# Two transformer layers on one core: q and k of layer 2 projected straight into transposed form

**Profiler page.** How to read it: one execution, slowest core, us unless ns; L and a number is a source line. 1 busy time by engine, 2 the same in 40 slices (tenths; PEclk the granted TensorE clock), 3 DMA queues, 4 the chain that set the end, 5 groups by cost and what they waited for, 6 DMA issues and landing times.

```text
span 1532.8 us, 32317 instructions
## 1 busy us (share of the span) xinstructions
PE 1464.1 (96%) x9184; PEld 1281.3 (84%) x9184; DVE 1261.6 (82%) x2878; ACT 867.4 (57%) x2329; POOL 593.7 (39%) x634
## 2 busy tenths in 40 slices
PE   5999999999999999998899999999999999999886
PEld 4888888888888887887788888888888888888775
DVE  6787667766677669999888889998888899998788
ACT  4665666656666556655454555555555455546864
POOL 3333333233333235555533333333333335443454
PEclk8999999999999999999999999999999999999999
DMA  4112211111111121222111121112111211110011
GB/s 138 63 64 74 69 59 57 55 68 68 49 67 55 68 89 64 87 68 75 63 55 68 68 82 68 62 54 82 69 55 68 82 69 69 49 55 27 2 35 62
DMA packets 57584, 98.99 MB, mean 65 GB/s; under 512 B 6736, under 2 KB 13264, under 8 KB 57552
## 3 DMA queue, kind: packets, MB, share of 16 engines
q1 hardware_dynamic: 57408, 98.55, 18.5%
q10 hardware_dynamic: 144, 0.07, 0.0%
HBM read 28.33 MB, written 4.19 MB: 21 GB/s over the span
## 4 chain that ended last, share of the span: by engine, by line
PE 75%; DVE 12%; issue 6%; ACT 4%; POOL 2%; DMA 1%; ACTq 0%; DVEq 0%; SPq 0%; POOLq 0%
PE ps_proj L1538 29%; PE ps_y L1617 10%; PE ps_s L1572 10%; PE ps_tr L1555 7%; PE ps_o L1604 6%; PE ps_tr L1591 5%; PE ps_o L1606 5%; DVE qk L959 1%; DVE rot_b L951 1%; DVE probs L977 1%; DVE scratch L941 1%; PE ps_s L1578 1%; ACT rot_b L841 1%; DMA y<-in_weights 1%; DVE neg_max L964 1%
## 5 line engine op out<-in xcount | busy, mean ns | idle before, releaser
L413 POOL TENSOR_TENSOR rot_a<-scratch,rope_sb 128x512 f32<-128x512 f32 x128 | 184.1, 1440 | 248.7 <-DVE scratch L941 127.1
L601 ACT ACTIVATE probs<-ps_s,neg_max 128x256 f32<-128x256 f32 (+1 forms) x512 | 224.4, 449 | 52.4 <-DVE neg_max L968 34.4
L1538 PE MATMUL ps_proj<-w_high,xq_high 128*128 (+1 forms) x504 | 217.3, 431 | 0.0
L1538 PE MATMUL ps_proj<-w_high,xq_low 128*128 (+1 forms) x504 | 199.4, 396 | 0.0
L1538 PE MATMUL ps_proj<-w_low,xq_high 128*128 (+1 forms) x504 | 197.8, 393 | 0.0
L977 DVE TENSOR_SCALAR probs<-probs,inv_sum 128x256 f32<-128x256 f32 (+1 forms) x512 | 173.9, 382 | 9.1
L402 POOL TENSOR_TENSOR meansq<-sumsq,eps_sum 128x4 f32<-128x4 f32 x128 | 28.0, 218 | 382.7 <-DVE sumsq L922 382.7
L1617 PE MATMUL ps_y<-w_high,oT_high 128*128 (+1 forms) x512 | 158.1, 309 | 10.3 <-DVE oT_low L989 8.1
L1572 PE MATMUL ps_s<-qkT_high 128*128 128x256 f32 (+1 forms) x512 | 161.0, 315 | 5.6 <-ACT probs L601 2.9
L1604 PE MATMUL ps_o<-probsT,v 128*128 128x256 f32 x512 | 154.2, 383 | 1.0 <-ACT probsT L585 0.6
L1555 PE MATMUL ps_tr<-ident_sb,qk 128*128 128x128 f32 x1024 | 145.7, 276 | 7.0 <-DVE qk L1295 3.4
(11 more groups left out here) (188 smaller groups left out, 3982.1 us busy)
## 6 DMA issues: line engine op xcount, KB each, us to landing
w_stage<-in_weights SPq DMA_DIRECT2D x64, 256.0 KB, 2.6
xq_high<-xT_high SPq DMA_DIRECT2D x63, 256.0 KB, 2.3
xq_low<-xT_low SPq DMA_DIRECT2D x63, 256.0 KB, 2.4
xv_high<-xT_high SPq DMA_DIRECT2D x63, 256.0 KB, 2.3
xv_low<-xT_low SPq DMA_DIRECT2D x63, 256.0 KB, 2.4
res<-in_x SPq DMA_DIRECT2D x14, 256.0 KB, 2.8
bias_sb<-in_bias_qk SPq DMA_DIRECT2D x4, 512.0 KB, 3.6
x_dram<-res SPq DMA_DIRECT2D x8, 256.0 KB, 2.0
```

Of the source, the lines that this page charges most:

```text
L413: pool.tensor_tensor(rot_a[:, i % 2].rearrange("p (h d) -> p h d", h=GH), scratch[:, i % 2].rearrange("p (h d) -> p h d", h=GH), cos, ALU. ...
L601: last = act.activation(probs[:, h, t, 0:n], ps_s[h % 2][:, t * T:t * T + n], ACT.Exp, bias=neg_max[:, h, t:t + 1], accum_out=row_sum[:, h ...
L1538: last = pe.matmul(dst[:], src[a][:, c, t * P:(t + 1) * P], w_cols(base, 2 * m + c, 0, GW, w), start=(n == 0), stop=(n == 5))
```

**Old kernel.**

- median of three executions: 1533.69 us (1533.12 to 1533.77)
- profiled execution, span from first to last instruction: 1532.8 us, its mean granted TensorE clock 0.993
- TensorE (PE) busy: 1464.1 us, 96% of the span
- VectorE (DVE) busy: 1261.6 us, 82%
- ScalarE (ACT) busy: 867.4 us, 57%
- GpSimd (POOL) busy: 593.7 us, 39%
- on the chain that ended last: PE 75%, DVE 12%, unexplained issue time 6%, ACT 4%

**Reference program.**

```python
def _rotate_half(x):
    x1, x2 = jnp.split(x, 2, axis=-1)
    return jnp.concatenate((-x2, x1), axis=-1)

q = (h @ wq + bq).reshape(b, s, H, HD).transpose(0, 2, 1, 3)
k = (h @ wk + bk).reshape(b, s, H, HD).transpose(0, 2, 1, 3)
...
q = q * cos + _rotate_half(q) * sin
k = k * cos + _rotate_half(k) * sin
scores = jnp.einsum('bhqd,bhkd->bhqk', q, k) / math.sqrt(HD)
```

**Patch.** In layer 2 the weights of a head become the stationary operand and the tokens the moving one, so that q and k arrive in PSUM with the head's features on the partitions. Each projection of four heads and 128 tokens, six matmuls of 512 columns, becomes one of two heads and 256 tokens, twelve matmuls of 256 columns. ScalarE adds the bias, now one value per partition, and scales q by 1/sqrt(128). The swap of the halves is now one between partitions: two transfers from SBUF to SBUF for each of the four tiles of a unit. GpSimd multiplies the swapped tile by sin, VectorE the plain one by cos, and VectorE adds. ScalarE writes the high part and GpSimd the low part. The 16 transposes of a unit go, and the tables of cos, sin and bias are transposed once at the start. The order of work on all engines is changed; `unit_2` stands for the variants.

```diff
-            def load_bias(g):
-                if g:
-                    sp.wait_ge(qk_biased, 4 * g * NB)
-                    sp.wait_ge(bias_in, 16 * g)
-                sp.dma_start(bias_sb[:], bias_qk[g:g + 1, :].rearrange("g c -> (g c)").partition_broadcast(P)).then_inc(bias_in, 16)
+            def swap_halves(V, i):
+                sp.wait_ge(qk_biased, 4 * (V - UL) + i + 1)
+                for half in range(2):
+                    lo, hi = half * (P // 2), (1 - half) * (P // 2)
+                    sp.dma_start(qk_swapped_sb[i % 2][lo:lo + P // 2], qk_biased_sb[i % 2][hi:hi + P // 2]).then_inc(swap_in[i % 2], 16)
...
+                if layer == 1:
+                    swap_halves(V, 0)
+                    swap_halves(V, 1)
                 if x1 is not None:
                     store_x1(x1)
+                if layer == 1:
+                    swap_halves(V, 2)
+                    swap_halves(V, 3)
                 if not (isinstance(V, int) and V == 2 * UL - 1):
                     sp.wait_ge(proj_done, 6 * V + 4)
                     if xT_count is not None:
                         sp.wait_ge(xT_ready, xT_count)
                     load_xq(V + 1)
...
-            def rotate_a(V, i):
+            def rotate_b(V, i):
                 n = 4 * (V - UL) + i
-                pool.wait_ge(qk_biased, n + 1)
+                pool.wait_ge(swap_in[i % 2], 64 * (V - UL) + 32 * (i // 2) + 32)
                 if not isinstance(V, int) or V > UL or i >= 2:
-                    pool.wait_ge(qk_ready, 4 * V + i - 1)
-                cos = rope_sb[:, 0, i % 2].unsqueeze(1).to_broadcast([P, GH, D])
-                pool.tensor_tensor(rot_a[:, i % 2].rearrange("p (h d) -> p h d", h=GH),
-                                   scratch[:, i % 2].rearrange("p (h d) -> p h d", h=GH), cos,
-                                   ALU.mult).then_inc(rot_a_done, 1)
-            def qk_part(V, i, layer):
-                rms_power(V, i) if layer == 0 else rotate_a(V, i)
+                    pool.wait_ge(rot_done, n - 1)
+                sin = rope_sb[:, 1].unsqueeze(1).to_broadcast([P, 2, T])
+                pool.tensor_tensor(rot_b[:, i % 2].rearrange("p (h t) -> p h t", h=2),
+                                   qk_swapped_sb[i % 2].rearrange("p (h t) -> p h t", h=2), sin,
+                                   ALU.mult).then_inc(rot_b_done, 1)
+            def low_qkT(V, j):
+                pool.wait_ge(qkT_high_done, 4 * V + j + 1)
+                pool.tensor_tensor(qkT_of(1, j % 2, j // 2), scratch[:, j % 2],
+                                   qkT_of(0, j % 2, j // 2).bitcast(F32), ALU.subtract).then_inc(qkT_low_done, 1)
...
+            def unit_2(U):
+                V = U + 1
+                split_high(U)
+                split_low(U)
+                rotate_b(V, 0)
+                rotate_b(V, 1)
+                low_qkT(V, 0)
+                low_qkT(V, 1)
+                rotate_b(V, 2)
+                rotate_b(V, 3)
+                low_qkT(V, 2)
+                low_qkT(V, 3)
...
+            def add_bias(V, i, heads):
+                which, pair = i % 2, i // 2
+                n = 4 * (V - UL) + i
+                act.wait_ge(proj_done, 6 * V + i + 1)
+                if isinstance(V, int) and V == UL and i < 2:
+                    act.wait_ge(tr_done, transposes_before(V - 1, 0) + 4)
+                if not isinstance(V, int) or V > UL or i >= 2:
+                    act.wait_ge(rot_b_done, n - 1)
+                    act.wait_ge(rot_a_done, n - 1)
+                for hh in range(2):
+                    head = bass.ds(heads + 2 * pair + hh, 1)
+                    last = act.activation(qk_biased_sb[i % 2][:, hh * T:(hh + 1) * T], ps_proj[i % 2][:, hh * T:(hh + 1) * T],
+                                          ACT.Identity, bias=bias_sb[:, which, head] if which else bias_q_sb[:, head],
+                                          scale=1.0 if which else float(D) ** -0.5)
+                last.then_inc(qk_biased, 1)
+            def high_qkT(V, j):
+                pair = j // 2
+                act.wait_ge(rot_done, 4 * (V - UL) + j + 1)
+                act.wait_ge(s_done, 4 * (V - 1) + 2 * pair + 2)
+                act.activation(qkT_of(0, j % 2, pair), scratch[:, j % 2], ACT.Copy).then_inc(qkT_high_done, 1)
...
+            def unit_2(U):
+                V = U + 1
+                heads, heads_v = first_head(act, U), first_head(act, V)
+                exp_head(U, 0, 1)
+                exp_head(U, 1, 1)
+                add_bias(V, 0, heads_v)
+                exp_head(U, 2, 1)
+                add_bias(V, 1, heads_v)
+                copy_probsT(U, 0, 1)
+                copy_probsT(U, 1, 1)
+                exp_head(U, 3, 1)
+                o_high(U, 0, 1, heads)
+                high_qkT(V, 0)
+                add_bias(V, 2, heads_v)
+                copy_probsT(U, 2, 1)
+                high_qkT(V, 1)
+                add_bias(V, 3, heads_v)
+                copy_probsT(U, 3, 1)
+                o_high(U, 1, 1, heads)
+                high_qkT(V, 2)
+                copy_v(U, 0, V)
+                high_qkT(V, 3)
+                copy_v(U, 1, V)
...
-            def add_bias(V, i):
-                n = 4 * (V - UL) + i
-                dve.wait_ge(proj_done, 6 * V + i + 1)
-                if i >= 2:
-                    dve.wait_ge(rot_a_done, n - 1)
-                    dve.wait_ge(rot_b_done, n - 1)
-                if isinstance(V, int) and V % NB == 0 and i == 0:
-                    dve.wait_ge(bias_in, 16 * ((V - UL) // NB + 1))
-                bias = bias_sb[:, (i // 2) * GW:(i // 2 + 1) * GW]
-                dve.tensor_tensor(scratch[:, i % 2], ps_proj[i % 2][:], bias, ALU.add).then_inc(qk_biased, 1)
-            def rotate_b(V, i):
+            def rotate_a(V, i):
                 n = 4 * (V - UL) + i
                 dve.wait_ge(qk_biased, n + 1)
                 if not isinstance(V, int) or V > UL or i >= 2:
-                    dve.wait_ge(qk_ready, 4 * V + i - 1)
-                swapped = scratch[:, i % 2].rearrange("p (h s d) -> p h s d", h=GH, s=2)[:, :, ::-1, :]
-                sin = rope_sb[:, 1, i % 2].rearrange("p (s d) -> p s d", s=2).unsqueeze(1).to_broadcast([P, GH, 2, D // 2])
-                dve.tensor_tensor(rot_b[:, i % 2].rearrange("p (h s d) -> p h s d", h=GH, s=2), swapped, sin,
-                                  ALU.mult).then_inc(rot_b_done, 1)
+                    dve.wait_ge(rot_done, n - 1)
+                cos = rope_sb[:, 0].unsqueeze(1).to_broadcast([P, 2, T])
+                dve.tensor_tensor(rot_a[:, i % 2].rearrange("p (h t) -> p h t", h=2),
+                                  qk_biased_sb[i % 2].rearrange("p (h t) -> p h t", h=2), cos,
+                                  ALU.mult).then_inc(rot_a_done, 1)
             def rotate_sum(V, i):
                 n = 4 * (V - UL) + i
                 dve.wait_ge(rot_a_done, n + 1)
                 dve.wait_ge(rot_b_done, n + 1)
-                dve.wait_ge(tr_done, 8 * V - (5 if i < 2 else 4))
-                dve.tensor_tensor(qk[:, i], rot_a[:, i % 2], rot_b[:, i % 2], ALU.add).then_inc(qk_ready, 1)
+                dve.wait_ge(qkT_low_done, 4 * V + i - 1)
+                dve.tensor_tensor(scratch[:, i % 2], rot_a[:, i % 2], rot_b[:, i % 2], ALU.add).then_inc(rot_done, 1)
...
             def unit_2(U):
                 V = U + 1
                 heads = first_head(dve, U)
-                low_qkT(U, 0, 1)
-                low_qkT(U, 1, 1)
-                add_bias(V, 0)
-                low_qkT(U, 2, 1)
                 row_max(U, 0, 1)
-                low_qkT(U, 3, 1)
                 row_max(U, 1, 1)
                 normalise(U, 0, 1)
-                rotate_b(V, 0)
                 normalise(U, 1, 1)
                 row_max(U, 2, 1)
-                add_bias(V, 1)
-                add_bias(V, 2)
+                rotate_a(V, 0)
+                normalise(U, 2, 1)
+                rotate_a(V, 1)
                 row_max(U, 3, 1)
-                rotate_b(V, 1)
-                normalise(U, 2, 1)
+                rotate_sum(V, 0)
                 normalise(U, 3, 1)
-                rotate_sum(V, 0)
                 o_low(U, 0, 1, heads)
-                rotate_b(V, 2)
-                add_bias(V, 3)
                 rotate_sum(V, 1)
+                rotate_a(V, 2)
+                rotate_a(V, 3)
+                o_low(U, 1, 1, heads)
                 rotate_sum(V, 2)
-                o_low(U, 1, 1, heads)
-                rotate_b(V, 3)
                 rotate_sum(V, 3)
                 add_y(U)
...
+            def project_T(i, base):
+                which, pair = i % 2, i // 2
+                for hh in range(2):
+                    n = 0
+                    for c in range(NE):
+                        for a, w in PASSES:
+                            lo = base + (2 * which + c) * GW + (2 * pair + hh) * D
```

(203 more changed lines are left out.)

313 lines of the change are left out of this document (137 added, 176 removed).

**Effect.** Run time went up by 5.3%.

The changed kernel takes 1614.28 us (1613.69 to 1614.83) against 1533.73 us: a ratio of 1.0526, with a 95% interval of 1.0513 to 1.0539. It is slower by 80.5 us. The profiled execution took 1614.83 us and spans 1613.0 us.

A forecast was written before the change was run, and what follows sets the result against it. The prediction took TensorE to bound layer 2. From 1533.7 us it took 52 us for freed TensorE work, added 16 us of new waits and 1.5 us of table transposes, giving about 1499 us, range 1478 to 1528 us.

The forecast's parts named there:

- TensorE is the limit of layer 2: In layer 2 before the change, TensorE is the limit: busy 298.80 of 300 us at the full granted clock.
- The change frees 1.62 us of TensorE a unit: Layer 2: dropping 16 transposes saves 1.74 us, smaller projection matmuls cost 0.12 us; 52 us over 32 units.
- New waits of TensorE, 0.5 us a unit: Layer 2: bias and high-part steps ahead of ScalarE's probability copies make TensorE wait, an estimated 16 us in all.
- strongest way to the other side: ScalarE's list, fed late, delays probability copies over 2.5 us a unit; unit 21 us, about 1561 us; slower: chance 0.12.
- the rival: The slower case: late-fed ScalarE holds back probability copies over 2.5 us a unit, about 1561 us; chance of slower 0.12.
- GpSimd gets four more steps and still fits: Layer 2: GpSimd, busy 109.82 of 300 us before, takes four more steps of 1.39 us a unit and still fits.
- The swap transfers as a danger: Layer 2: swap transfers, with GpSimd's slow steps, could feed ScalarE's list late; part of the case of about 1561 us.
- The table transposes at the start, 1.5 us: At the kernel's start, transposing the tables costs a microsecond or two, entered in the sum as 1.5 us.

**Why the prediction was wrong.**

The forecast was 1499 us, by a sum of 52 us saved and 16 us of new waits. The kernel took 1614.28 us. The main cause: the rotary work of the next unit reaches ScalarE late, through GpSimd and VectorE, and ScalarE's fixed list has it ahead of the copies of the transposed probabilities that TensorE needs now. TensorE waits 31.3 us in 300 us for these copies. With only the copies of heads 2 and 3 moved ahead, the kernel took 1539.23 us; with only GpSimd's eight rotary steps of a unit (products with sin and low parts) cut to 64 of 512 columns, 1510.44 us; with both, 1480.01 us. Either one alone takes away nearly all of the loss or more, and only both together bring TensorE back to its limit. The narrow steps leave most of the rotary work undone, so they show a cause and not a kernel to use: the fastest one with the whole computation, with the copies moved ahead, is still 0.4% slower than the kernel before.

- *TensorE is the limit of layer 2.* That was right for the kernel before (298.80 of 300 us) and is right again with both cures (297.31). It is not so for the changed kernel (267.32).
- *The change frees 1.62 us of TensorE a unit.* That was right: with both cures the transposes save 1.75 us a unit and the projections cost 0.16 more, 1.59 in all. The unit fell by only 0.97 us, from 20.16 to 19.19, since TensorE loses 0.64 us at the product with v even there. By the traces the whole kernel gains 54.6 us with both cures, close to the 52 us of this term, but by luck: only 22 of them come from the 23 plain units, and the rest from the hand-over between the layers and the last units, where VectorE had been nearly full (132.78 of 140 us), and of which the forecast had no term.
- *New waits of TensorE, 0.5 us a unit.* This is the step that failed. They are 2.4 us a unit, 31.3 us in about 13 units. The 0.5 was an estimate with no row behind it. The forecast named the place, ScalarE's list, and gave it as its strongest way to the other side, 1561 us, with a chance of 0.12 for slower; but it judged by busy shares. ScalarE is busy 175.85 of 300 us and still late: it stood idle 21.7 us in 300 for rotary sums with the copies behind them, and the high part and the bias that it makes there (0.63 and 0.82 us in one such wait) come on top. The hold-up of over 2.5 us that the rival named is about what was measured; its unit of 21 us was too short (23.29), as it left out, among others, the lower clock.
- *GpSimd gets four more steps and still fits.* It fits by its sum (174.72 of 300 us) and is too slow by its place. Before, GpSimd's product was needed by the transposes of the next unit; now its product with sin lies ahead of sum, high part, bias and copy of the unit that runs. And it holds up its neighbour: VectorE's rotary sum went from 683 to 1197 ns, and was back at 682 ns with GpSimd's steps cut to 64 columns. The Trainium skill says in "SBUF — State Buffer", section "SBUF: two separate sides", that VectorE and GpSimd share a pair of ports which one instruction holds to its end, also where VectorE's operation has two inputs from SBUF and GpSimd's reads SBUF. The trace agrees: the rotary sum has two such inputs, while the low part of the attention output, which reads PSUM, took 477 ns before and 478 ns after. The kernel before held a possible sign of it: there VectorE's product with sin took 860 ns beside GpSimd's of 1386 ns.
- *The swap transfers as a danger.* They were named among the causes that could feed ScalarE late. Without them the changed kernel took 1607.91 us, and with the copies first 1541.43 us without them against 1539.23 with them. Leaving them out is no cure, though each takes about 2.3 us to land. VectorE's product with cos took longer without them (1067 ns in place of 817, and with the copies first 1483 in place of 836), so what the transfers cost by themselves stays open.
- *A cost that the forecast left out.* After a wait of 1.51 us TensorE ran 3.4 us at half its clock, and twelve matmuls took up to 2.56 us in place of 1.41. Over 300 us the granted clock was 0.94, at most 18 us or 1.4 us a unit. With the copies first it was 1.00, and also with only GpSimd's steps cut, where TensorE's longest wait for a copy was 0.9 us.
- *The table transposes at the start, 1.5 us.* No run shows this cost: VectorE's first addition to y starts at 52.9 us before and at 51.5 us after.

What stays open: how much of GpSimd's part is the length of its own steps, and how much the stretching of VectorE's. A kernel with one and without the other was not tried. Nor was a kernel with GpSimd's steps cut and no transfers; with the steps cut alone GpSimd stood idle 67.5 us in 300 for the transfers.

**What to carry to other kernels.**

When work moves to an engine with time to spare, look at where it lands in that engine's list, not at its share: an entry whose input is late holds up every entry behind it, and an engine at 59% can bind a full one. Put what the limiting engine needs now ahead of what the next unit needs later, and look for a second cause when one cure brings back the loss but not the gain: here it took both to keep TensorE as full as before. Two-input work on GpSimd also has to be charged to VectorE where VectorE has two-input work of its own: here the rotary sum went from 683 to 1197 ns.

**What the runs showed of the hardware.**

- VectorE's operations on two SBUF tiles of 128 by 512 took 682 to 686 ns (sum) and 692 to 718 ns (product with cos) with GpSimd's steps cut to 64 columns, and 1197 ns and up to 1483 ns beside GpSimd's steps of 1288 to 1547 ns.
- GpSimd makes a low part of 128 by 512 in 1288 ns, where VectorE took 688 ns for the same tile, with one of its two inputs in PSUM. The Trainium skill, "GPSIMD Engine Reference", section "4.1 Engine selection", gives GpSimd as about half as fast in operations with two inputs; these rows agree, at 1.9.
- The granted clock of TensorE fell to 0.50 right after a wait of 1.51 us that followed two of 0.30 and 0.24 us, and stayed there for 3.4 us. Twelve matmuls of 256 columns took 2.56 us at this level and 1.41 us at the full one.
